# A four-layer graph network: weight loads moved to a second queue in the setup, and its work put in another order

## What was changed

The weight loads are issued by ACT instead of SP. Three semaphores count loads: `loads` the 11 index loads on SP, `wloads` 13 weight loads on ACT, `cloads` the 28 loads of attention vectors into single columns, also on ACT, behind the others. SP waits only for the memsets of the index tiles. The count `v` is replaced by a semaphore for each event. VectorE takes the weights' work first, then the index tiles, then flags and masks, then the bias rows, and at the end copies the index transposes and the small products. TensorE transposes the three index tiles in a row, into separate columns of PSUM.

```diff
--- before.py
+++ after.py
@@ -180,62 +180,39 @@
     bparts = [AR[0:1, 8192 + 256 * i:8448 + 256 * i].bitcast(BF16) for i in range(3)]
 
     wloads = sem("set_weight_loads")
-    loads, mem, v, pe, ac, pl, st0 = (sem(n) for n in
-        ("set_loads", "set_memset", "set_dve", "set_pe", "set_act", "set_pool", "set_stores"))
+    cloads = sem("set_column_loads")
+    loads, mem, c0_in, w_in, w_out, i_in, rows_made, bias_made, pe, ac, pl, st0 = (sem(n) for n in
+        ("set_index_loads", "set_memset", "set_c0_clipped", "set_weights_in", "set_weights_out", "set_indices_in",
+         "set_rows_made", "set_bias_made", "set_pe", "set_act", "set_pool", "set_stores"))
     FULLQ = E // 256
     REST = E - FULLQ * 256
     with nc.Block() as block:
-        nload = [0]
-
         @block.sync
         def _(sp):
             def load(dst_ap, src_ap):
-
-                sp.dma_start(dst_ap, src_ap).then_inc(loads if nload[0] < 16 * 11 else wloads, 16)
-                nload[0] += 16
-
-
-            sp.wait_ge(mem, 1)
+                sp.dma_start(dst_ap, src_ap).then_inc(loads, 16)
+
+            sp.wait_ge(mem, 2)
             load(D_flat[0:FULLQ, :], dst[0:FULLQ * 256].rearrange("(q j) -> q j", j=256))
             load(D_flat[FULLQ:FULLQ + 1, 0:REST], dst[FULLQ * 256:E].rearrange("(q j) -> q j", q=1))
             load(S_flat[0:FULLQ, :], src[0:FULLQ * 256].rearrange("(q j) -> q j", j=256))
             load(S_flat[FULLQ:FULLQ + 1, 0:REST], src[FULLQ * 256:E].rearrange("(q j) -> q j", q=1))
-            load(Ty_flat[0:FULLQ, :], etype[0:FULLQ * 256].rearrange("(q j) -> q j", j=256))
-            load(Ty_flat[FULLQ:FULLQ + 1, 0:REST], etype[FULLQ * 256:E].rearrange("(q j) -> q j", q=1))
             load(Dn_flat[0:FULLQ, :], dst[1:1 + FULLQ * 256].rearrange("(q j) -> q j", j=256))
             load(Dn_flat[FULLQ:FULLQ + 1, 0:REST - 1], dst[FULLQ * 256 + 1:E].rearrange("(q j) -> q j", q=1))
             load(Dp_flat[0:1, 1:256], dst[0:255].rearrange("(q j) -> q j", q=1))
             load(Dp_flat[1:FULLQ, :], dst[255:FULLQ * 256 - 1].rearrange("(q j) -> q j", j=256))
             load(Dp_flat[FULLQ:FULLQ + 1, 0:REST + 1], dst[FULLQ * 256 - 1:E].rearrange("(q j) -> q j", q=1))
-            load(W0s[:, :], W0)
-            load(W1ns, W1n)
-            load(W1es, W1e)
-            load(W2s, W2.rearrange("r h d -> h r d"))
-            load(W3s[:, :, :], W3.rearrange("f (h c) -> f h c", h=H))
-            load(b2r, b2)
-            for h in range(H):
-                hp = slice(h * HC, (h + 1) * HC)
-                load(BK0[hp, h:h + 1], as0[h, :].rearrange("(c a) -> c a", a=1))
-                load(BK0[hp, 4 + h:5 + h], ad0[h, :].rearrange("(c a) -> c a", a=1))
-                for part in range(3):
-                    load(BK1[hp, 4 * part + h:4 * part + h + 1],
-                         a1[h, part * HC:(part + 1) * HC].rearrange("(c a) -> c a", a=1))
-                load(A3c[:, h:h + 1], as3[h, :].rearrange("(c a) -> c a", a=1))
-                load(A3c[:, 4 + h:5 + h], ad3[h, :].rearrange("(c a) -> c a", a=1))
-            for col, row in ((b0c, b0), (b3c, b3)):
-                load(col[:, :], row.rearrange("(c a) -> c a", a=1))
-            for wide, row in ((c0b[:, :], b0), (g2b[:, :], g2), (be2b[:, :], be2), (be3b[:, :], be3), (g3b, g3)):
-                load(wide, row.rearrange("(a c) -> a c", a=1).broadcast_to([P, F]))
-            nload.append(nload[0])
-
-            sp.wait_ge(v, 1)
+            load(Ty_flat[0:FULLQ, :], etype[0:FULLQ * 256].rearrange("(q j) -> q j", j=256))
+            load(Ty_flat[FULLQ:FULLQ + 1, 0:REST], etype[FULLQ * 256:E].rearrange("(q j) -> q j", q=1))
+
+            sp.wait_ge(rows_made, 1)
             for row, tile in ((CUB, cUb), (CUR, cU), (CNR, cN), (TYR, fTyb)):
                 sp.dma_start(row.rearrange("a (q j) -> (a q) j", j=256), tile).then_inc(st0, 16)
             for i, tile in enumerate(type_masks):
                 sp.dma_start(MKB[i:i + 1, :].rearrange("a (q j) -> (a q) j", j=256), tile).then_inc(st0, 16)
             for part in range(3):
                 sp.dma_start(b2p[part * R:(part + 1) * R, :], b2parts[part]).then_inc(st0, 16)
-            sp.wait_ge(v, 8)
+            sp.wait_ge(bias_made, 1)
             for part in range(3):
                 sp.dma_start(bc3[part:part + 1, :], bparts[part]).then_inc(st0, 16)
             sp.wait_ge(st0, 16 * (4 + R + 3 + 3))
@@ -248,7 +225,8 @@
                                base=0, pattern=[[-1, P]], channel_multiplier=1).then_inc(pl, 1)
             pool.iota(SLI, pattern=[[P, NT]], base=0, channel_multiplier=1).then_inc(pl, 1)
 
-        total_loads = 16 * (11 + 6 + H * 7 + 2 + 5)
+        WIDE_LOADS = 16 * (5 + 5 + 3)
+        COLUMN_LOADS = 16 * H * 7
 
         @block.vector
         def _(dve):
@@ -261,12 +239,14 @@
                 dve.wait_ge(chain, n[0])
 
             chain = sem("set_chain")
+            link(dve.memset(AR[:, 5632:5660], 0.0))
+            dve.nop().then_inc(mem, 1)
             for tile, value in ((D_flat, N), (Dn_flat, N), (Dp_flat, N), (S_flat, 0), (Ty_flat, 0)):
                 link(dve.memset(tile, value))
             link(dve.memset(AR[0:1, 512:513].bitcast(I32), -1))
 
             link(dve.memset(Dn_flat[96:98, 255:256], -1))
-            link(dve.memset(AR[:, 5632:5660], 0.0))
+            dve.nop().then_inc(mem, 1)
             link(dve.memset(LS[:, :, :], 0.0))
             link(dve.memset(LD[:, :, :], 0.0))
             link(dve.memset(LE[:, :], 0.0))
@@ -276,79 +256,52 @@
             link(dve.memset(epsc[:, 1:2], EPS * EPS))
             for i in range(4):
                 link(dve.memset(X[i][:, :, F:F + 1], -1.0))
-            dve.nop().then_inc(mem, 1)
-            dve.wait_ge(loads, 16 * 11)
-            for f, i in ((fD, D_flat), (fDn, Dn_flat), (fDp, Dp_flat), (fS, S_flat), (fTy, Ty_flat)):
-                link(dve.tensor_copy(f, i))
-            link(dve.tensor_tensor(cU, fD, fDp, ALU.is_equal))
-            link(dve.tensor_tensor(cN, fD, fDn, ALU.is_equal))
-            link(dve.tensor_copy(cUb, cU))
-            link(dve.tensor_copy(fTyb, fTy))
-            dve.wait_ge(wloads, total_loads - 16 * 11)
-
-            for r, tile in enumerate(type_masks):
-                link(dve.tensor_scalar(tile, fTy, float(r), None, ALU.is_equal))
+
+            dve.wait_ge(pl, 3)
+            link(dve.tensor_scalar(CEN, ident[:, :], -1.0 / F, None, ALU.add))
+            link(dve.tensor_copy(SLOTF[:, :], SLI))
+            dve.wait_ge(wloads, WIDE_LOADS)
+            link(dve.tensor_tensor(Wm, W3s[:, 0, :], W3s[:, 1, :], ALU.add))
+            link(dve.tensor_tensor(Wm, Wm, W3s[:, 2, :], ALU.add))
+            link(dve.tensor_tensor(Wm, Wm, W3s[:, 3, :], ALU.add))
+            link(dve.tensor_scalar(Wm, Wm, 1.0 / H, None, ALU.mult))
+            dve.nop().then_inc(w_in, 1)
+            link(dve.tensor_scalar(tA, c0b[:, :], 0.0, None, ALU.min))
+            dve.nop().then_inc(c0_in, 1)
+            link(dve.tensor_scalar(tB, c0b[:, :], 0.0, -1.0, ALU.max, ALU.add))
+            link(dve.tensor_copy(g3c, g3b))
             for part in range(3):
                 link(dve.tensor_copy(b2parts[part], b2r))
                 if part < 2:
                     link(dve.tensor_copy(b2back, b2parts[part]))
                     link(dve.tensor_tensor(b2r, b2r, b2back, ALU.subtract))
-            dve.nop().then_inc(v, 1)
-            link(dve.tensor_scalar(fG, fD, float(N - 1), None, ALU.min))
-            link(dve.scalar_tensor_tensor(fO, cN, float(FAR), fD, ALU.mult, ALU.add))
-
-            link(dve.tensor_scalar(tA, c0b[:, :], 0.0, None, ALU.min))
-            dve.nop().then_inc(v, 1)
-            link(dve.tensor_scalar(tB, c0b[:, :], 0.0, -1.0, ALU.max, ALU.add))
-            dve.wait_ge(ac, 1)
-            link(dve.tensor_tensor(c0b[:, :], tA, tB, ALU.add))
-
-            dve.wait_ge(pl, 3)
-            link(dve.tensor_scalar(CEN, ident[:, :], -1.0 / F, None, ALU.add))
-            link(dve.tensor_copy(g3c, g3b))
-            link(dve.tensor_copy(SLOTF[:, :], SLI))
-
-            link(dve.tensor_tensor(Wm, W3s[:, 0, :], W3s[:, 1, :], ALU.add))
-            link(dve.tensor_tensor(Wm, Wm, W3s[:, 2, :], ALU.add))
-            link(dve.tensor_tensor(Wm, Wm, W3s[:, 3, :], ALU.add))
-            link(dve.tensor_scalar(Wm, Wm, 1.0 / H, None, ALU.mult))
-            dve.nop().then_inc(v, 1)
-
             dve.wait_ge(pe, 1)
             link(dve.tensor_copy(W0T, BK[0][:, 0:P]))
             link(dve.tensor_copy(W1T[:, :], BK[0][:, P:2 * P]))
             link(dve.tensor_copy(WmT, BK[0][:, 2 * P:3 * P]))
             link(dve.tensor_copy(W3T, BK[1][:, :].rearrange("p (h f) -> p h f", h=H)))
+            dve.nop().then_inc(w_out, 1)
             link(dve.tensor_copy(W2T[:, 0:4, :], BK[2][:, :].rearrange("p (h f) -> p h f", h=4)))
             link(dve.tensor_copy(W2T[:, 4:8, :], BK[3][:, :].rearrange("p (h f) -> p h f", h=4)))
-            dve.nop().then_inc(v, 1)
```

(136 more changed lines are left out.)

## The computation

```python
for layer in (L0, L1, L2, L3):        # two kinds of attention, one relation-wise sum, attention again
    h = maximum(layernorm(x), 0)
    x = x + layer(h, edges, weights)
# L0: h@W in 4 heads, softmax over a destination's edges, sum, + bias, elu
# L1: h@W_node.T, edge features @ W_edge.T, softmax with leaky relu, sum
# L2: (h @ W[type].T + b[type])[src], summed by dst, + h, layernorm * gamma + beta
# L3: h@W with self loops, softmax, sum, mean of heads + bias, layernorm, relu, + h
```

## The kernel as it stood

| what | us |
|---|---|
| median of three runs | 4015.15 |
| lowest, highest | 4007.57, 4020.22 |
| the profiled execution | 3987.35 |
| span of its profile | 3985.6 |
| VectorE busy | 3014.2 |
| TensorE busy | 2801.5 |
| GpSimd busy | 2539.9 |
| ScalarE busy | 2179.3 |

### Its profile

One profiled execution on the slowest core, in us unless ns is written; L12 is line 12 of the kernel. 1 busy time (PEld: TensorE's weight loads), 2 busy tenths in 40 slices (PEclk: granted clock), 3 DMA queues, 4 the chain that ended last, 5 costly groups with the idle time before them and its releaser, 6 DMA issues. The chain is left out here.

```text
span 3985.6 us, 48159 instructions
## 1 busy us (share of the span) xinstructions
PE 2801.5 (70%) x8712; PEld 1347.0 (34%) x8712; DVE 3014.2 (76%) x11838; ACT 2179.3 (55%) x6749; POOL 2539.9 (64%) x2318
## 2 busy tenths in 40 slices
PE   1565651554699983666677777888888599379997
PEld 1222220211244431444344443444444333134443
DVE  3344435666599987999899998999999433589997
ACT  0222220122488873888788885777777455123333
POOL 1777770566567752666677776777777477147777
PEclk9888885555799996888777788999999699689998
DMA  2999992777455543766655544555555255289996
GB/s 72 266 280 276 276 274 94 188 192 186 113 160 163 163 146 95 214 211 210 183 156 153 156 140 138 160 160 161 163 162 162 74 164 160 85 274 327 326 325 228
DMA packets 742417, 741.12 MB, mean 186 GB/s; under 512 B 98065, under 2 KB 530610, under 8 KB 742116
## 3 DMA queue, kind: packets, MB, share of 16 engines
q1 hardware_dynamic: 698212, 650.88, 53.2%
q0 software_dynamic: 43904, 87.17, 8.8%
HBM read 486.78 MB, written 254.11 MB: 186 GB/s over the span
## 5 line engine op out<-in xcount | busy, mean ns | idle before, releaser
L707 PE MATMUL Q<-WW,U3T 128*128 128x256 f32 x1568 | 490.1, 467 | 0.0
L773 POOL DMA_INDIRECT ARENA<-T,IDX x392 | 390.2, 995 | 127.3 <-issue 103.9
L606 POOL TENSOR_TENSOR X<-X,be2b 128x512 f32<-128x512 f32 x196 | 237.0, 1209 | 266.3 <-ACT UU L676 176.4
L707 PEld LDWEIGHTS Q<-WW,U3T 128*128 128x128 f32 x1568 | 343.7, 230 | 151.2 <-issue 98.5
L887 DVE TENSOR_TENSOR X<-X,c0b 128x512 f32<-128x512 f32 x196 | 136.1, 695 | 298.1 <-DMA X<-in_x_dram 296.7
L1539 POOL DMA_INDIRECT T<-ARENA,ENDN x196 | 196.9, 1004 | 210.2 <-DVE ARENA L1481 154.4
L643 ACT ACTIVATE U<-X,SMnm,SMr 128x128 f32<-128x128 f32 x784 | 320.4, 481 | 0.0
L901 DVE BATCH_NORM_STATS2 STS<-ARENA 128x6 f32<-128x128 f32 x784 | 169.5, 279 | 166.5 <-DMA ARENA<-T,IDX 166.5
L773 POOL DMA_INDIRECT ARENA<-in_x_dram,SRC x196 | 203.7, 1039 | 143.1 <-POOLq L98 77.3
L1712 PE MATMUL BK<-ARENA,W2T 128*128 128x512 f32 x392 | 220.8, 669 | 103.8 <-DVE ARENA L1830 103.8
L965 PE MATMUL BK<-ident,ARENA 128*128 128x128 f32 x588 | 105.0, 308 | 260.3 <-DMA ARENA<-in_x_dram,GDST 227.9
(11 more groups left out here) (267 smaller groups left out, 7867.9 us busy)
## 6 DMA issues: line engine op xcount, KB each, us to landing
ARENA<-AL SPq DMA_DIRECT2D x296, 256.0 KB
T<-X SPq DMA_DIRECT2D x196, 258.0 KB, 3.6
ARENA<-T SPq DMA_DIRECT2D x196, 258.0 KB
X<-T SPq DMA_DIRECT2D x196, 258.0 KB
T<-X SPq DMA_DIRECT2D x196, 256.0 KB, 3.1
X<-in_x_dram SPq DMA_DIRECT2D x195, 256.0 KB, 5.8
out_dram<-O SPq DMA_DIRECT2D x195, 256.0 KB, 2.7
T<-ARENA SPq DMA_DIRECT2D x98, 258.0 KB
```

The costliest lines, as they stand in the source:

```text
L606: pool.tensor_tensor(x, x, be2b[:, :].unsqueeze(1).broadcast_to([P, G, F]), ALU.add).then_inc(d_xb, 1)
L707: last = te.matmul(Q[:, g, :], U3T[s5 % 2][:, g * P:(g + 1) * P], WW3[:, :], start=False, stop=g % 2 == 1)
L773: pool.indirect_dma_start(out=SR[b][:, g, :], out_offset=None, in_=source, in_offset=bass.IndirectOffsetOnAxis(ap=index[:, c * G + g:c * G ...
```

## Expected

The prediction took one unoverlapped setup chain, gated first by the index loads, as the bound; its terms summed to 46.5 us against 79.06 us, 32 us less, giving 3983 us (0.8% faster), range 3967 to 4000 us.

## Measured

The kernel now needs 0.94% less time.

| what | before | after |
|---|---|---|
| median of five runs, us | 4016.46 | 3976.51 |
| lowest and highest, us | 4007.57, 4020.22 | 3964.02, 3982.40 |
| ratio to before | | 0.9906, interval 0.9889 to 0.9924 |
| span of the profile, us | 3985.6 | 3980.6 |
| first gather of the next stage, us | 79.06 | 47.73 |

The kernel became 0.94% faster; the medians differ by 40 us, and the interval of the ratio is 30.5 to 44.6 us. The setup became 79.06 - 47.73 = 31.3 us shorter.

A forecast was written before the change was run, and what follows sets the result against it.

The forecast's parts named there:

- one chain no later work overlaps: Setup, up to the next stage's first gather at 79.06 us: one chain bounds it, so 32 us less should all reach the end.
- 14.92 us wait for the last weight load: Setup, VectorE until 42.49 us: laid to all loads standing in one queue with one count covering them.
- When the indices land: Index loads in setup: issued about 1.7 us earlier, given back to sharing with weights; landing near 24.5 to 26 us.
- the sum: New setup chain to the next stage's first gather: 25 + 2 + 1.5 + 6 + 7 + 3 + 2 = 46.5 us.
- the rival that it named: Index transfer shares its DMA engine, lands near 55 us; gain gone, about 4017 us; within 0.3% given 0.10.
- VectorE's operations on index tiles: Setup, after the indices land: six VectorE operations at about 0.35 us, 2 us.
- transposes: Setup, after VectorE's index-tile operations: six transposes, 1.5 us.
- small matmuls: Setup, after the transposes: as before the change, 61.29 to 67.20 us there, 6 us.
- VectorE after them: Setup, after the last matmul: VectorE's work as before, 7 us, plus ten index copies of 0.3 us, 3 us.
- barrier: End of setup: barrier and start of the gather cost about 2 us instead of 4.7 us.
- type masks and flags: Setup: masks (2.59 us) and flags (about 2 us) run beside TensorE.
- bias stores: End of setup: they go out ahead of the index copies, so their landing is hidden.

## Afterwards

### Why the prediction was right

**What bounds the setup.** It was said that the setup is one chain no later work overlaps, so that what it loses the kernel gains. That held and is the main cause of the result: the first gather of the next stage starts at 47.73 us instead of 79.06 us, 31.3 us earlier, and the measured gain of 40 us has an interval of 30.5 to 44.6 us. With the same new setup followed by an idle-running chain on ScalarE that put the first gather at 79.86 us, the kernel took 4002.87 us against 4001.22 us of the kernel before, a ratio of 1.0015 (0.9992 to 1.0037). So the gain is the earlier start: by that interval a second cause could bring about 3 us at most.

**Which part carries it.** The prediction summed both parts and named the removed 14.92 us wait for the last weight load, but it put no price on each. It laid that wait to one queue and one count for all loads. The kernel before in fact counted the 11 index loads apart; the one count of the wait was that of the 41 weight loads, the 28 columns among them. The second queue alone, with the old order, brought the first gather to 67.02 us (12.0 us earlier, ratio 0.9977). The new order with three counts, all loads on one queue, brought it to 58.41 us (20.65 us earlier, ratio 0.9936). Together they are 32.7 us, close to the 31.3 us of both, so the parts hardly overlap. Seen along the chain, the last wait for a load ended 16.35 us earlier (26.14 instead of 42.49 us), and from there to the gather it took 21.6 us instead of 36.6 us. The order, tried together with the counts, is the larger part: in the old one the masks, the sums of weights, their transposes and the copies of those all stood ahead of the first index transpose, from 42.49 to 57.82 us, and TensorE and VectorE then took turns over three index tiles.

**When the indices land.** They were expected at 24.5 to 26 us and taken as 25 us in the sum; VectorE got them at 26.14 us. Of the terms of the sum this one was the furthest off, 1.1 us too small. The prediction saw 24 GB/s and took it that the loads had room beside the weights; the rival that it named was a narrow transfer that shares its DMA engine with the weights and lands 30 us later. What happened lies between: the loads went out 1.64 us earlier and were taken 1.75 us later, so the sharing cost 3.4 us, where the sum had allowed about 2.3 us, and not 30 us. A kernel with the same order and all loads on one queue says the same: there the last 1 KB packet of the indices ended at 22.1 us, in the changed kernel at 25.5 us. That the loads are narrow because of their 97 rows was shown by splitting each into 96 rows and one: all index loads had moved by about 12 us, VectorE no longer waited for them, and the first gather came at 41.80 us. The Trainium skill, "DMA: Bandwidth & Descriptors", section "Why a DMA increments its semaphore by 16 and not by 1", states that a DMA issued from SP or ACT runs on the largest number of engines up to 16 that divides the slowest dimension of both of its sides, which makes one engine for 97 rows and 16 for 96. The traces agree: the loads of 97 rows moved 24 GB/s with a DMA share of 0.07, about one engine of 16, and with 96 rows the last two slices of loading, indices and weights together, moved 124 and 134 GB/s.

**The chain behind them.** Term by term, predicted and measured: VectorE's operations on index tiles 2 us, 2.3 us with the hand-over (26.14 to 28.45); transposes 1.5 us, 1.0 us (28.45 to 29.49); small matmuls 6 us, 5.9 us (29.49 to 35.40); VectorE after them 7 + 3 us, 10.5 us (35.40 to 45.91); barrier 2 us, 1.8 us (45.91 to 47.73). The type masks and flags did run beside TensorE. The bias stores, issued from 40.38 us, held nothing up, as the gather came 1.8 us after VectorE's last copy. The sum gave 46.5 us; 47.73 us came. Against 79.06 us the sum is 32.6 us less, which the prediction wrote as 32.

**The time.** 3983 us was predicted, 3976.51 us measured, inside the range of 3967 to 4000 us. The forecast took its 32 us off a median of 4015 us. The 40 us of medians against 31.3 us of setup are not a second effect: 31.3 us is within the interval, and the start moved back on ScalarE leaves room for 3 us, not for 9. The 40 us owe something to the five runs of the kernel before that they are taken from. Its later sets, of 25 and 19 runs, have medians of 4003.71 and 4001.22 us, from which 3976.51 us would be 27 and 25 us less. The same 32 us off these would have forecast 3969 to 3972 us, also inside the range. The changed kernel was not timed again beside them, so by the times alone the gain is 25 to 40 us; that it is 31 us rests on the traces.

**Why the two traces alone would mislead.** Their spans differ by 5.0 us, not by 31.3 us. The profiled execution of before (3987.35 us) is shorter than each of its five timed runs, and that of after (3982.40 us) is the longest of its five. The lead of the changed kernel is 31.3 us at the first gather, 21.9 us at the first gather of the third stage (1013.1 and 991.2 us), and 2.6 us at that stage's last gather (1462.8 and 1460.2 us). Windows of 50 us in the second half of this stage, first two of before, then three of after (us, then busy time of TensorE, its loads, VectorE, ScalarE and GpSimd, granted clock, DMA share and GB/s):

```profile
1263.00:1313.00 50.00, 49.89 (x199) 22.75 (x197) 49.49 (x289) 43.42 (x143) 37.01 (x35) 1.00 0.56 161
...
1363.00:1413.00 50.00, 49.82 (x199) 22.60 (x198) 49.47 (x289) 42.92 (x144) 37.72 (x34) 1.00 0.56 164
```

```profile
1241.00:1291.00 50.00, 45.64 (x170) 19.90 (x169) 45.69 (x267) 37.47 (x124) 34.59 (x30) 0.93 0.52 142
1291.00:1341.00 50.00, 48.03 (x198) 23.68 (x196) 46.99 (x276) 44.55 (x150) 35.56 (x32) 1.00 0.58 162
1341.00:1391.00 50.00, 47.17 (x174) 21.17 (x175) 43.32 (x254) 37.56 (x118) 30.83 (x29) 0.93 0.50 140
```

The profiled execution of before held the full 2.4 GHz through these windows and did 199 matmuls in each; that of after had stretches at 1.2 GHz in two of three (a mean of 0.93) and did 170 and 174 there, and 198 in the window at full clock. Whether the clock fell because work was late, or the work was late because of the clock, these rows don't tell. The slower stage is no mark of the change: the changed kernel with 96-row loads ran the same stage in 450.1 us, as before did (449.7 us), while the old order with only the second queue took 466.9 us. The 9.4 us of lead lost ahead of this stage lie in a stretch, from the first gather of all to the first of this stage, that took 934.0 us in before and 943.5 us in after. It took 938 to 950 us in the traces of all other kernels tried, 944.1 us in the one with the old order and the second queue and 945.4 us in the one with the start put back on ScalarE. The only trace of before is of an execution shorter than each of its 49 timed ones, so this is likely the better luck of that execution; a second trace of before would show it.

### What to carry to other kernels

What is taken off a setup that no stage overlaps comes off the whole, however small the setup is beside the span, and its waits are read from the first rows of the timeline: count loads by who needs them, let the engines take the work in the order in which it arrives, and only then look for a second queue, which brought the smaller part here. Look at the GB/s of a load that stays the gate; here 23 GB/s came of tiles of 97 rows, and 96 rows and one cured it. A delay put back in front of the next stage tests whether a gain is all in the start, but try it on more than one engine and over more than one execution: here the delay on ScalarE gave the answer, and the one on VectorE brought 25 us of its own.

### What the runs showed of the hardware that was not expected

- The third stage has a second way to run. With a 31 us chain on VectorE ahead of it, which nothing read, VectorE's operations on two SBUF tiles fell onto GpSimd's additions: 128x4 in 1.22 us instead of 0.15 us, four of 128x128 in 2.07 us instead of 1.14 us, and the distance from chunk to chunk went from 9.1 us to 11.1 us. The stage took 492 us instead of 450 us. It held to the end of the stage. A likely reason, not tested, is that the late index operation also delays GpSimd's next gathers (by 1.62 us in the chunk read), so that the two engines meet again in the next chunk. The Trainium skill, "SBUF — State Buffer", section "Who interferes with whom", states that a VectorE instruction with two SBUF inputs contends with a GpSimd instruction that reads SBUF, and calls the port pair that the two share an exclusive lock. The trace agrees: the 1.22 us operation began 0.11 us into an addition of GpSimd of 1.31 us and ended 0.02 us after it.
- What starts it stays open. The kernel with the chain on VectorE took more than 4014 us in ten of twelve runs, the one with the chain on ScalarE in one of ten, and 68 tiny memsets on VectorE with no delay gave four of ten runs that lie 39 us above the others in the mean. That the long runs of the last two have the slow third stage is likely by their size, but no trace shows it. A late start alone doesn't bring it as a rule; the length of VectorE's stream may.
- Weights on a second queue held up the slow index loads only a little: with the old order and the same start at 4.93 us VectorE had the indices at 27.22 us instead of 24.39 us, 2.8 us later.
